# Vision tower on one core: patches and image experts in a 128 + 64 split, routing of the last layer moved forward

### What does this kernel compute?

```python
# patch embedding (PD = 768 values of a patch)
h = patches @ W + b + pos                              # [64, 36, 192]
# feed-forward of layer 1: one of 3 experts for a whole image (HID = 768)
p = softmax(mean(x, tokens) @ Wg.T); e = argmax(p)     # x = layernorm(h)
h += p[e] * (gelu(x @ W1[e] + b1[e]) @ W2[e] + b2[e])
# feed-forward of layer 3: 6 of 128 experts for a token, and a shared MLP for all
sig = sigmoid(x @ Wg.T); idx = top_k(sig + e_bias, 6)
w = 2.5 * sig[idx] / sum(sig[idx])
h += sum_k w[k] * expert[idx[k]](x) + (silu(x @ Wsg) * (x @ Wsu)) @ Wsd
# each expert takes its (token, k) pairs in order of their rank among the pairs of that expert
```

### What does the change do?

Patches: the first two patch groups are issued ahead of the next stage's loads, with four buffers; two groups are taken together. Features 0 to 127 are one product for each group, features 128 to 191 of the two groups are two 64-wide products side by side in one bank. ScalarE copies features 96 to 191 into a tile of 96 partitions, 32 partitions at a time, and VectorE adds bias and position from there. Image experts: the 64 upper features of x are set up on partitions 0 to 63 and again on 64 to 127 by three DMAs in the stage before; W1 is laid out to match on the host; up products are done in twos, down products as in the patch stage with two groups side by side; VectorE reads the places of 16 images at the start of a turn. Last route stage: the first triple is chosen and marked in pairs 0 to 2, each later triple two pairs sooner, and the ranks of triple u at pair 5u + 4 instead of 5u + 7; counts move forward with them.

```diff
@@ -323,49 +323,85 @@
 def patch_block(nc, m, w, load, patches):
...
+    LONG, REST, CH, DUOS = 128, D - 128, PD // 128, GROUPS // 2
+    s = carve(m.scratch[:], {f"patch{j}": (128, (CH, N), F32) for j in range(4)} | {
+        f"tail{j}": (P, (2, N), F32) for j in range(2)})
...
+    s_in = sems[:4]
+    long = lambda p, a: m.psum[:, 4 * (p % 2) + a, 0:N]
+    part = lambda a: slice(REST * a, REST * a + REST)
+    rest = lambda p, a: m.psum[part(a), 4 * (p % 2) + 2, 0:N]
+    at = lambda p, a: slice((2 * p + a) * N, (2 * p + a) * N + N)
+    images = lambda t: t.rearrange("p (b l) -> p b l", l=L)
     with nc.Block() as block:
         @block.sync
         def _(sp):
...
+            for g in range(GROUPS):
+                if g == 2:
+                    load(sp)
+                if g >= 4:
+                    sp.wait_ge(S["rest"], g // 2 - 1)
+                sp.dma_start(s[f"patch{g % 4}"], patches[g]).then_inc(s_in[g % 4], 16)
         @block.tensor
         def _(pe):
...
             pe.wait_ge(m.loaded, m.due)
...
+            for p in range(DUOS):
+                if p >= 2:
+                    pe.wait_ge(S["first"], p - 1)
+                    pe.wait_ge(S["moved"], p - 1)
+                patch = [s[f"patch{(2 * p + a) % 4}"] for a in range(2)]
+                for a in range(2):
+                    pe.wait_ge(s_in[(2 * p + a) % 4], 16 * (p // 2) + 16)
+                    for k in range(CH):
+                        last = nc.tensor.matmul(long(p, a), w["W"][:, k, 0:LONG], patch[a][:, k, :],
+                                                start=k == 0, stop=k == CH - 1)
+                    last.then_inc(S["long"], 1)
+                for k in range(CH):
+                    for a in range(2):
+                        last = nc.tensor.matmul(rest(p, a), w["W"][:, k, LONG:D], patch[a][:, k, :],
+                                                start=k == 0, stop=k == CH - 1)
+                last.then_inc(S["rest"], 1)
+        @block.scalar
+        def _(act):
+            for p in range(DUOS):
+                tail = s[f"tail{p % 2}"]
+                if p >= 2:
+                    act.wait_ge(S["second"], p - 1)
+                for a in range(2):
+                    act.wait_ge(S["long"], 2 * p + a + 1)
+                    nc.scalar.activation(tail[0:32, a, :], long(p, a)[P:LONG, :], ACT.Copy)
+                act.wait_ge(S["rest"], p + 1)
+                for a in range(2):
+                    for q in range(2):
+                        last = nc.scalar.activation(tail[32 + 32 * q:64 + 32 * q, a, :],
+                                                    rest(p, a)[32 * q:32 * q + 32, :], ACT.Copy)
+                last.then_inc(S["moved"], 1)
         @block.vector
         def _(dve):
...
             dve.wait_ge(m.loaded, m.due)
...
+            def place(p, a, c, src):
+                return nc.vector.scalar_tensor_tensor(
+                    out=images(m.h[:, c, at(p, a)]), in0=images(src), scalar=w["b"][:, c:c + 1],
+                    in1=w["pos"][:, c:c + 1, :].broadcast_to([P, GB, L]), op0=ALU.add, op1=ALU.add)
+            for p in range(DUOS):
+                for a in range(2):
+                    dve.wait_ge(S["long"], 2 * p + a + 1)
+                    last = place(p, a, 0, long(p, a)[0:P, :])
+                last.then_inc(S["first"], 1)
+                dve.wait_ge(S["moved"], p + 1)
+                for a in range(2):
+                    last = place(p, a, 1, s[f"tail{p % 2}"][:, a, :])
+                last.then_inc(S["second"], 1)
     finish(nc, sems)
...
@@ -1626,14 +1662,18 @@
...
         def _(sp):
+            sp.dma_start(xl[P:128, :], x[0:32, 1, :]).then_inc(S["spread"], 16)
+            for q in range(2):
+                sp.dma_start(xr[64 * q:64 * q + 64, :], x[32:P, 1, :]).then_inc(S["spread"], 16)
             load(sp)
+            sp.wait_ge(S["spread"], 48)
         @block.tensor
@@ -1718,20 +1758,27 @@
     finish(nc, sems)
-def image_expert_block(nc, m, load, x, table, factor, w1, b1, w2, b2):
-    PLACES, CH = IMAGE_GROUPS * GB, HID // 128
+def image_expert_block(nc, m, load, xs, table, factor, w1, b1, w2, b2):
+    PLACES, CH, LONG = IMAGE_GROUPS * GB, HID // 128, 128
+    DUOS, REST = CH // 2, D - LONG
     s = carve(m.scratch[:], {f"{k}{j}": v for j in range(2) for k, v in (
-        ("x", (P, (2, N), F32)), ("hidden", (128, (CH, N), F32)), ("scaled", (P, (2, N), F32)))})
+        ("x", (128, (2, N), F32)), ("hidden", (128, (CH, N), F32)), ("scaled", (P, (2, N), F32)),
+        ("tail", (P, (N,), F32)))})
     wb = carve(m.full[:, 4:8, :].rearrange("p a t -> p (a t)"), {f"{k}{j}": v for j in range(2) for k, v in (
-        ("w1", (P, (2, HID), F32)), ("b1", (128, (CH,), F32)), ("w2", (128, (CH, D), F32)), ("b2", (P, (2,), F32)))})
...
-    up = lambda k: m.psum[:, k % 4, 0:N]
+    up = lambda j, n, a: m.psum[:, 2 * ((DUOS * j + n) % 2) + a, 0:N]
+    long = lambda j: m.psum[:, 4 + 2 * j, 0:N]
+    part = lambda a: slice(REST * a, REST * a + REST)
+    rest = lambda j: m.psum[part(j), 5, 0:N]
...
@@ -1764,72 +1811,95 @@
             with pool.Fori(0, trips(pool)) as i:
                 for j in range(2):
                     t = 2 * i + j
...
+                    pool.wait_ge(S["up"], DUOS * t + DUOS)
                     own_wait(pool, S["pool_turn"])
                     for n in range(GB):
                         at = token(pool, GB * t + n)
...
+                        last = nc.gpsimd.tensor_copy(s[f"x{j}"][:, :, n * L:n * L + L], xs[:, :, bass.ds(at, L)])
                     last.then_inc(S["gathered"], 1)
         @block.tensor
         def _(pe):
...
+            pe.sem_inc(S["up"], 2 * DUOS)
             with pe.Fori(0, trips(pe)) as i:
                 for j in range(2):
...
                     pe.wait_ge(s_w1[j], 32 * i + 32)
                     pe.wait_ge(S["gathered"], t + 1)
...
+                    w, x = wb[f"w1{j}"], s[f"x{j}"]
+                    for n in range(DUOS):
+                        pe.wait_ge(S["hidden"], CH * t + 2 * n + 2 * CH - 2)
+                        for a in range(2):
+                            k = 2 * n + a
+                            nc.tensor.matmul(up(j, n, a), w[:, k * 128:k * 128 + 128], x[:, 0, :],
+                                             start=True, stop=False)
+                        for a in range(2):
+                            last = nc.tensor.matmul(up(j, n, a), w[part(a), HID + n * 128:HID + n * 128 + 128],
+                                                    x[part(a), 1, :], start=False, stop=True)
                         last.then_inc(S["up"], 1)
                 for j in range(2):
...
                     pe.wait_ge(s_w2[j], 32 * i + 32)
                     pe.wait_ge(S["hidden"], CH * t + 3 * CH)
                     pe.wait_ge(S["scaled"], 2 * t + 2)
...
+                    for k in range(CH):
+                        last = nc.tensor.matmul(long(j), wb[f"w2{j}"][:, k, 0:LONG], s[f"hidden{j}"][:, k, :],
+                                                start=k == 0, stop=k == CH - 1)
+                    last.then_inc(S["long"], 1)
+                for k in range(CH):
+                    for j in range(2):
+                        last = nc.tensor.matmul(rest(j), wb[f"w2{j}"][:, k, LONG:D], s[f"hidden{j}"][:, k, :],
+                                                start=k == 0, stop=k == CH - 1)
+                last.then_inc(S["rest"], 1)
         @block.scalar
         def _(act):
...
             act.sem_inc(S["hidden"], 2 * CH)
+            act.sem_inc(S["rest"], 1)
             with act.Fori(0, trips(act)) as i:
+                act.wait_ge(S["rest"], i + 1)
                 for j in range(2):
                     t = 2 * i + j
...
+                    for n in range(DUOS):
+                        act.wait_ge(S["up"], DUOS * t + n + 1 + 2 * DUOS)
+                        for a in range(2):
+                            k = 2 * n + a
+                            nc.scalar.activation(s[f"hidden{j}"][:, k, :], up(j, n, a), ACT.Gelu,
+                                                 bias=wb[f"b1{j}"][:, k:k + 1]).then_inc(S["hidden"], 1)
+                for j in range(2):
+                    t = 2 * i + j
+                    tail = s[f"tail{j}"]
+                    act.wait_ge(S["scaled"], 2 * t + 2)
+                    act.wait_ge(S["long"], t + 1)
+                    nc.scalar.activation(tail[0:32, :], long(j)[P:LONG, :], ACT.Copy)
+                    act.wait_ge(S["rest"], i + 2)
+                    for q in range(2):
+                        last = nc.scalar.activation(tail[32 + 32 * q:64 + 32 * q, :],
+                                                    rest(j)[32 * q:32 * q + 32, :], ACT.Copy)
+                    last.then_inc(S["moved"], 1)
         @block.vector
         def _(dve):
...
             with dve.Fori(0, trips(dve)) as i:
+                tokens = [[token(dve, GB * (2 * i + j) + n) for n in range(GB)] for j in range(2)]
                 for j in range(2):
```

(138 more changed lines are left out.)

### Where does the old version spend its time?

How to read it: one execution, slowest core, us unless ns; L and a number is a source line. 1 busy time by engine, 2 the same in 40 slices (tenths; PEclk the granted TensorE clock), 3 DMA queues, 4 the chain that set the end, 5 groups by cost and what they waited for, 6 DMA issues and landing times. The chain is left out here.

```text
span 2594.1 us, 38509 instructions
## 1 busy us (share of the span) xinstructions
PE 2124.9 (82%) x10708; PEld 1393.4 (54%) x10708; DVE 1273.2 (49%) x2176; ACT 1076.8 (42%) x2307; POOL 950.5 (37%) x826
## 2 busy tenths in 40 slices
PE   7977979799996898978577777653999969995995
PEld 5754644345554666436233333342878756774884
DVE  1646621588862233147599999750111116982111
ACT  0546342666652133345756666441223224321332
POOL 0000310056631000000288888633434330674665
PEclk9987989899998999988699999956999988997997
DMA  3102010100003201000000000012655542001665
GB/s 133 33 28 65 26 61 18 48 1 0 0 1 87 60 8 36 5 9 6 0 1 0 0 0 0 1 30 91 176 153 173 161 113 75 14 8 55 182 177 142
DMA packets 89277, 141.28 MB, mean 54 GB/s; under 512 B 32749, under 2 KB 67591, under 8 KB 85868
## 3 DMA queue, kind: packets, MB, share of 16 engines
q1 hardware_dynamic: 68232, 122.53, 14.6%
q0 software_dynamic: 20960, 17.72, 4.4%
HBM read 113.07 MB, written 23.89 MB: 53 GB/s over the span
## 5 line engine op out<-in xcount | busy, mean ns | idle before, releaser
L3483 DVE TENSOR_TENSOR scratch<-scratch,psum 128x512 f32<-128x512 f32 (+1 forms) x116 | 73.9, 637 | 475.5 <-ACT scratch L3461 475.5
L2445 POOL TENSOR_TENSOR scratch<-scratch 128x864 f32<-128x864 f32 x128 | 257.3, 2013 | 31.1 <-DVE scratch L2499 28.0
L2499 DVE TENSOR_TENSOR_SCAN scratch<-psum,scratch 128x864 f32<-128x864 f32 x128 | 250.4, 1956 | 21.9 <-POOL scratch L2425 5.1
L1557 POOL TENSOR_TENSOR scratch<-full,scratch 128x576 f32<-128x576 f32 x96 | 134.7, 1404 | 260.7 <-ACT scratch L1513 237.5
L2398 ACT ACTIVATE psum<-full,rates 128x280 f32 (+1 forms) x384 | 170.4, 486 | 113.4 <-DVE scratch L2499 113.4
L3409 PE MATMUL psum<-scratch,full 128*128 128x256 f32 (+1 forms) x928 | 212.7, 373 | 0.0
L2324 PE MATMUL psum<-scratch,identity 128*128 128x512 f32 (+1 forms) x512 | 208.6, 532 | 0.0
L3409 PEld LDWEIGHTS psum<-scratch,full 128*128 128x128 f32 (+1 forms) x928 | 162.2, 188 | 39.5 <-issue 27.8
L3328 POOL DMA_INDIRECT scratch<-rows,scratch x108 | 103.5, 958 | 211.3 <-PE psum L3391 184.6
L3461 ACT ACTIVATE scratch<-psum 128x512 f32<-128x512 f32 (+1 forms) x116 | 64.6, 557 | 246.9 <-PE psum L3413 246.9
L3346 POOL DMA_INDIRECT sums<-scratch x92 | 139.0, 1510 | 42.8 <-issue 20.4
(11 more groups left out here) (495 smaller groups left out, 4217.5 us busy)
## 6 DMA issues: line engine op xcount, KB each, us to landing
full<-a_w SPq DMA_DIRECT2D x24, 1152.0 KB, 5.1
full<-f_Wgu SPq DMA_DIRECT2D x22, 696.0 KB, 5.2
full<-a_w SPq DMA_DIRECT2D x24, 576.0 KB
full<-f_W SPq DMA_DIRECT2D x16, 576.0 KB, 4.1
full<-f_Wdown SPq DMA_DIRECT2D x22, 348.0 KB
sums<-zeros SPq DMA_DIRECT2D x24, 288.0 KB
scratch<-patches SPq DMA_DIRECT2D x8, 864.0 KB, 4.4
full<-sums SPq DMA_DIRECT2D x24, 288.0 KB, 5.9
```

What stands on the lines that cost most here:

```text
L1557: nc.gpsimd.tensor_tensor(s[f"b{p % 2}"], delta[:, part(p):part(p) + 1, span(i, N)].broadcast_to([128, 2, N]), s[f"bc{p % AHEAD}"], ALU.mu ...
L2445: nc.gpsimd.tensor_tensor(s[f"b{q % 2}"], s["dtx"], s[f"bc{q % 2}"].broadcast_to([128, C, N]), ALU.mult).then_inc(S["b"], 1)
L2499: nc.vector.tensor_tensor_scan(flat(s[f"h{q % 2}"]), a[q % 2], flat(s[f"b{q % 2}"]), 0.0, ALU.mult, ALU.add).then_inc(S["scan"], 1)
```

### How fast was the old version?

| | us |
|---|---|
| median of 3 runs (lowest, highest) | 2599.77 (2597.37, 2602.74) |
| the profiled execution, its span | 2595.93, 2594.1 |
| TensorE busy, weight loads busy | 2124.9, 1393.4 |
| VectorE, ScalarE, GpSimd busy | 1273.2, 1076.8, 950.5 |
| patch stage: TensorE's products, first start | 13.0 |
| image experts: first up product, last down product starts | 802.8, 897.9 |
| last route stage: first, last up product starts | 2171.9, 2345.7 |

### Did it help?

Change in run time: -1.2%.

The changed kernel takes 2568.64 us (median of 4 runs, 2566.76 to 2572.64), the kernel before 2598.57 us beside it: ratio 0.9883, 95% interval 0.9865 to 0.9901, so 29.9 us less. The forecast was 2567 us. The profiled execution took 2572.64 us (span 2570.9 us).

What follows compares the result with a forecast made beforehand. TensorE was taken to bound two of the three stages touched, with VectorE nearly full in the routing. 2599.8 - 11 (patches) - 21 (image experts) - 1 (routing) gave about 2567 us, 8 in 10 between 2555 and 2584 us.

Steps and rivals of the forecast that it cites:

- A 64-wide pair side by side costs what one product does, so a product falls by a quarter.: Patch stage and image experts: each product split into 128 and 64 features falls from 12 units to 9.
- Patches: -11 us.: Patch stage: 12.4 us off TensorE's 49.6 us, 1 us from earlier loads, about 2 us lost to copies; net -11 us.
- Image experts: -21 us.: Image experts: 384 products a quarter shorter give -24 us, closer last adds about -1 us, some 4 us lost; net -21 us.
- The adds behind the last product: End of image experts: 8 adds after TensorE's end become 16 closer ones, places read beforehand, about -1 us.
- late weights and to copies: Image experts: late second weights and the copies in front of the GELUs give back some 4 us.
- the early reading of the places: Image experts: places read beforehand let the last adds stand closer, about -1 us; no cost for the reads was stated.
- Routing: at most some 3 us are won up to VectorE's add, net -1 us.: Last route stage: scatters starting two to three pairs sooner go off the end, at most some 3 us; net -1 us.
- The other half of the step: Last route stage: first triple crowded into three pairs on nearly full VectorE holds up shared MLP's early pairs a few us.

### Why was the prediction right on the total, and wrong in two of its terms?

The forecast was 2567 us, the measured time 2568.64 us. The main cause of the gain is that two 64-wide products side by side take the place of two longer ones: TensorE's products ran for 38.6 us instead of 49.6 us in the patch stage, and for 83.0 us instead of 95.5 us in the image experts. By the traces the measured 29.9 us come from the image experts (-15.0 us), the patch stage (-10.7 us, of which a slower first norm gave back 3.7 us) and the last route stage (-7.6 us). Each part run alone took its share: the image stages alone 0.9949 of the kernel before, the last route stage alone 0.9958, the patch stage alone 0.9983 (an interval that just reaches 1); multiplied, 0.989, where the whole change measured 0.9883.

- *A 64-wide pair side by side costs what one product does, so a product falls by a quarter.* Right where a whole run of such pairs follows one another, as in the split over output columns: 96 records of 128 x 64 took 12.5 us, and the down products of two groups went from 11.6 to 9.1 us, the patches' products by as much. Wrong in the up products, split over input rows, where pairs and full products alternate: a turn of them went from 11.6 to 11.1 us, 4% and not 25%. Each switch between 128-row and 64-row products costs 0.2 us, and there were twelve in a turn. With every second duo (two full products and one pair) turned round, so that half the switches fall away and the products stay, two duos took 3.31 us instead of 3.71 us. The Trainium skill, "TensorEngine Tiling (Array Packing)", section "Key Properties", says "Mode switching requires drain"; these runs agree, with 0.2 us for a switch. The rows that would have shown it were in the trace of before, in the shared MLP of the last route stage: 288 records of 64 x 116, side by side in twos, took 40.6 us where 288 of 128 x 116 took 70.8 us, more than half, and 0.34 us of standing weight loads lie ahead of each set of 64-row products. The forecast went by a pair that is split over columns and stands in one long run.

```profile
L2640 PE MATMUL psum<-full,weights 128*116 128x256 f32 x288 | 70.8, 389 | 1.1 <-DMA full<-full 1.1
...
L2644 PE MATMUL psum<-full,weights 64*116 64x256 f32 x288 | 40.6, 400 | 0.0
```
```profile
2204.08 0.71 PEld L2644 LDWEIGHTS psum<-full,weights 64*116 64x116 f32 x8 [0.34 <-issue]
```

- *Patches: -11 us.* The stage gave 10.7 us, for the reasons forecast: TensorE's products took 10.9 us less (12.4 us were forecast), it started at 11.1 us where it was 13.0 us, and the copies ahead of the last sums put 2.0 us more between its end and the next stage. Missed was what followed: TensorE is idle for 3.7 us ahead of the first norm, not 1.7 us, and its granted clock was 0.50 (1.2 GHz) at the start of the norm, which took 3.7 us longer.
- *Image experts: -21 us.* Measured -15.0 us. The term that was mis-sized is that of the up products, above: about 2 us of the 12 us given to them. The down products gave 4 x 2.5 = 10 us. The adds behind the last product gave about 2.5 us, more than the 1 us forecast: from the end of TensorE to the next stage it was 11.8 us, and became 9.3 us. Eleven adds, not 8, stood behind the end of TensorE before. Of the 4 us that were to be lost to late weights and to copies nothing shows: 10, 2 and 2.5 us make up nearly all of the measured gain. The forecast also gave the early reading of the places no price. A turn of VectorE, 12.0 us of which stand ahead of its first sum where these reads are, takes 20.2 us, as long as TensorE's. With half the switches gone TensorE's turn fell to 19.0 us, and the stage became only 1.4 us shorter. So removing the switches alone would hardly have brought the 21 us.
- *Routing: at most some 3 us are won up to VectorE's add, net -1 us.* Wrong. The last scatter ended only 1.1 us behind VectorE's last add, and the time between the last scatter and the next stage was counted as nothing; it was 11.2 us. Without the 18 scatters of the last three tiles, all else as before, the stage lost 11.4 us. That is the main cause of the gain in this stage: the scatters now end 13 us ahead of VectorE's last add. The other half of the step held: with the first triple crowded on VectorE, TensorE stood idle for some 3 us between 8 and 72 us from the start of the stage, where it had not, and the last add came 3.8 us later in its stage; 11.4 - 3.8 = 7.6 us. The trace of before had a like silence behind its three other stages that end on GpSimd's indirect transfers: 9.1, 8.3 and 10.6 us from the end of the last one to the next instruction or load (no run takes those away).

The errors, 6 us too much in the experts, 3.7 us missed in the norm and 6.6 us too little in the routing, nearly cancelled; that the total came so close is luck. What GpSimd does in the 11.2 us, when a scatter lands 2 us after its issue by the profile's transfers (the median), no row shows; that stays open. So does how much of the slower first norm is due to the longer idle time.

### What carries over to other kernels?

Packing two half-sized products side by side paid here where a whole run of them followed one another; in strict alternation with full-sized ones the switches took most of the gain, so count the switches and order the products to have few. For a stage that ends on scatters, read its end from the first instruction of the next stage and not from the last scatter. When one engine's turn is shortened, compare it with the next engine's whole turn, the unlabelled time ahead of its first instruction included.

### What did the runs show of the hardware that was not expected?

- A switch between 128-row and 64-row products cost TensorE 0.2 us in the up products, as a mean of the two directions (3.71 us for two duos with four switches, 3.31 us with two).
- 11.2 us passed between the end of GpSimd's last scatter and the next stage, and went away when the last 18 scatters were left out.
- VectorE stood for 12.0 us ahead of the first sum of a turn, where 16 places are read from a table; if the reads alone fill this time, which no run shows, that is an estimated 0.75 us for each. With half the switches gone and TensorE's turn at 19.0 us, VectorE's turn of 20.1 us was the longer one.
